# Attention with a mixture of experts: where in a step the expert products stand

## The diff under test

Inside a step, the expert work that TensorE did behind the second pair of scores and maxima is done behind the fourth, just ahead of the values. ScalarE's copies and the gating move with it, behind the fourth exponential; the copy of the down product goes from the fourth exponential of an even step to the first of the odd step after. VectorE's first product of a tile moves from behind the third maximum to behind the fourth.

```diff
 # ScalarE
-                        if h == 1 and k is not None:
+                        if h == 3 and k is not None:
                             if s % 2:
                                 gating(k)
                                 if k + 1 < MOE_TILES:
                                     copy_x(k + 1)
                             elif k:
                                 copy_h(k - 1)
-                        if h == 3 and k and s % 2 == 0:
+                        if h == 0 and k and s % 2:
                             copy_y(k - 1)
 # VectorE
                         ring((n, s, h))
-                        if k is not None and s % 2 and h == 2:
+                        if k is not None and s % 2 and h == 3:
                             silus(k)
 # TensorE
                         ring((n, s, h))
                         if h == 1 and (n, s) == (FIRST_MOE - 1, NS - 1):
                             turn_x(0)
-                        if h == 1 and k is not None:
+                        if h == 3 and k is not None:
                             if s % 2 == 0:
                                 if k:
                                     turn_h(k - 1)
```

## The computation

```
x  = L0_attn_idx                      # 4 x 1024 x 256, float32
xn = layernorm(x)
q, k, v = xn @ Wq + bq, xn @ Wk + bk, xn @ Wv + bv      # 16 heads of 16
attn = softmax(causal(q k^T / 4)) v   # per head, 1024 x 1024
a  = attn @ Wo + bo
# mixture of experts: top 2 of 8, by softmax over the two router logits
for e in range(8):
    g, u = clip(silu(xn @ Wg[e]), -7, 7), xn @ Wu[e]
    moe += ((g * u) @ Wd[e]) * w_e
out = x + a + moe
```

## The kernel as it stood

| | |
|---|---|
| median of three runs | 1129.33 us |
| profiled execution, its own time | 1130.81 us |
| span of its trace | 1129.1 us |
| TensorE products, busy | 982.0 us (87%) |
| VectorE busy | 610.4 us (54%) |
| ScalarE busy | 516.8 us (46%) |
| GpSimd busy | 299.4 us (27%) |
| mean granted TensorE clock | 0.832 |

### Profiler output for the unedited kernel

The page is one execution under the profiler, slowest core; times in us unless marked ns, Lnnn a source line. Parts: engine busy times, 40 slices in busy tenths (PEclk is TensorE's granted clock), DMA queues, the critical chain, the costliest instruction groups (busy, mean ns, idle before and its releaser), DMA issues. The chain is left out here.

```text
span 1129.1 us, 18077 instructions
## 1 busy us (share of the span) xinstructions
PE 982.0 (87%) x5810; PEld 542.5 (48%) x5810; DVE 610.4 (54%) x1257; ACT 516.8 (46%) x1206; POOL 299.4 (27%) x402
## 2 busy tenths in 40 slices
PE   0888429899999999999999999999999999982665
PEld 0677315445454545445454545455454545432554
DVE  5776647554545455565556555555656565111444
ACT  1323100354444355565556565556556565761222
POOL 5110000334353522222122212212221222222444
PEclk9999755565555579999999999999999999995556
DMA  6899489344536251515334251515244211114675
GB/s 180 287 342 313 154 111 246 124 127 114 127 109 127 90 99 49 90 39 86 68 66 82 47 90 45 89 45 89 56 74 76 54 40 38 49 33 148 207 222 172
DMA packets 101089, 129.92 MB, mean 115 GB/s; under 512 B 29584, under 2 KB 75920, under 8 KB 101008
## 3 DMA queue, kind: packets, MB, share of 16 engines
q1 hardware_dynamic: 87824, 97.34, 38.1%
q0 software_dynamic: 8960, 27.34, 7.1%
q10 hardware_dynamic: 4224, 4.19, 1.1%
HBM read 71.61 MB, written 56.69 MB: 114 GB/s over the span
## 5 line engine op out<-in xcount | busy, mean ns | idle before, releaser
L748 ACT ACTIVATE prob<-ps_s 128x512 f32<-128x512 f32 (+3 forms) x768 | 345.6, 490 | 291.5 <-PE ps_s L884 283.3
L776 DVE TENSOR_REDUCE neg_max<-ps_ring 128x1 f32<-128x512 f32 (+2 forms) x448 | 277.4, 649 | 193.5 <-PE ps_ring L857 105.8
L853 PE MATMUL ps_ring<-k_stack,q_stack 48*128 48x512 f32 (+3 forms) x768 | 315.7, 492 | 35.1 <-DMA k_stack<-parts_scratch 25.0
L884 PE MATMUL ps_s<-q_stack,k_stack 50*128 50x512 f32 (+3 forms) x768 | 298.1, 469 | 4.4 <-DMA q_stack<-max_part 3.5
L884 PEld LDWEIGHTS ps_s<-q_stack,k_stack 50*128 50x128 f32 x768 | 143.5, 215 | 172.3 <-issue 116.9
L693 POOL TENSOR_SCALAR_AFFINE_SELECT prob<-prob 128x512 f32<-128x512 f32 x128 | 80.9, 632 | 508.9 <-ACT prob L748 508.8
L898 PE MATMUL ps_o<-prob,v_ext 128*32 128x512 f32 (+3 forms) x1536 | 191.8, 577 | 0.0
L853 PEld LDWEIGHTS ps_ring<-k_stack,q_stack 48*128 48x128 f32 x768 | 147.1, 219 | 79.4 <-DVE neg_max L776 34.1
L776 DVE TENSOR_REDUCE neg_late<-ps_ring 128x1 f32<-128x512 f32 (+2 forms) x192 | 110.2, 599 | 83.7 <-PE ps_ring L857 81.9
L915 PE MATMUL ps_gu<-we,sx 128*128 x288 | 155.2, 621 | 0.0
L857 PE MATMUL ps_ring<-mask_of,mask_row 64*128 64x64 bf16 x1024 | 119.7, 214 | 0.0
(11 more groups left out here) (134 smaller groups left out, 980.5 us busy)
## 6 DMA issues: line engine op xcount, KB each, us to landing
q_stack<-parts_scratch SPq DMA_DIRECT2D x96, 128.0 KB
k_stack<-parts_scratch SPq DMA_DIRECT2D x96, 128.0 KB
slots_scratch<-we POOLq DMA_DIRECT2D x8, 1156.5 KB, 8.7
slot_in<-slots_scratch SPq DMA_DIRECT2D x72, 128.5 KB, 2.1
parts_scratch<-qk_hi SPq DMA_DIRECT2D x32, 256.0 KB, 3.6
parts_scratch<-qk_lo SPq DMA_DIRECT2D x32, 256.0 KB, 3.7
rows<-xn_scratch SPq DMA_DIRECT2D x32, 256.0 KB, 3.1
y_in<-y_scratch SPq DMA_DIRECT2D x32, 256.0 KB, 2.9
```

Of the source, the lines that this page charges most:

```text
L748: nc.scalar.activation(prob[:, s % P_SETS, h, :w], ps_s[:, U % S_BANKS, :w], ACT.Exp, scale=SCALE).then_inc(exp_done, 1)
L776: return nc.vector.tensor_reduce(dst, src, AX.X, ALU.max, negate=True)
L853: last = nc.tensor.matmul(ps_ring[:, slot, w * r:w * (r + 1)], q_stack[rows_a, n % STACKS, p0 + r, P * j:P * (j + 1)], k_stack[rows_a, n % ...
L884: nc.tensor.matmul(ps_s[:, U % S_BANKS, :w], k_stack[rows_a, n % STACKS, p, P * i:P * (i + 1)], q_stack[rows_a, n % STACKS, p, first:first ...
```

## A guess before measuring

TensorE was taken as the bound in the stage with the expert tiles. Ring waits of 39 + 13 + 9 = 61 us, less 30 us of lost waits, gave 31 us slower: 1160 us, range 1138 to 1188.

## Timing with the edit

Run time went up by 5.8%.

The changed kernel takes 1196.07 us (median of four, 1190.2 to 1198.77) against 1130.44 us in the same session: ratio 1.0576, 95% interval 1.0527 to 1.0626. It is slower by 66 us; the prediction had 31.

A forecast was written before the change was run, and what follows sets the result against it.

The forecast's parts named there:

- The main cause: Four unbroken pairs: third maximum waits for the first to be reduced, fourth for the second; 61 us over the expert stage.
- Loss per wide step: Steps with four maxima from group 4 on: 0.95 us more at plain 512 columns, 0.6 with masks, 0.4 at 384.
- The waits that were to go: After the break of values, which gains the products: waits for the exponential and VectorE go, 30 us credited over 612 us.
- Moving the output copy: On ScalarE: moving the copy frees ScalarE, which is not the bound; no time credited.
- The rival way: Saved half-height to full-height changes, 0.2 us at each of 140 breaks, plus waits worth 55 us: about 1110 us; faster 0.13.

## Looking back

### Why the prediction was too small

The main cause is the one that the prediction named: with four pairs of scores and maxima in a row, TensorE outruns VectorE and waits for a slot of the two-slot ring. Before, two pairs took 0.67 us and VectorE 1.29 us for their two maxima, and a break of products gave it the time. After, in a plain 512-column step, the third maximum starts at 1.32 us, the fourth at 1.92 and the products at 2.35, and the step takes 4.18 us in place of 3.17. Undoing the change in the steps with four maxima alone gave 1127.81 us, no loss at all; with it kept there too the kernel took 1196.07. Breaking the run with the values in place of the products gave 1155.17. With the maxima taken over a quarter of the columns in both kernels ("short maxima"), the cost of the change in the stage with experts fell from 63.0 to 26.5 us.

The Trainium skill says this in general, in "TensorEngine Tiling (Array Packing)", section "Performance Considerations": tiling speeds up TensorE but not the emptying of PSUM, which may become the bottleneck after a fourfold speed-up. The trace agrees, at two tiles: scores and maxima run on opposite halves of the rows, two pairs in 0.67 us, and VectorE needs 1.29 us to read two slots.

The prediction failed in its sum, at three steps: the price of a wide step was too small, the steps without maxima were charged nothing, and the clock was taken to stay full. A group has twelve steps, 0 to 11: eight wide ones (384 or 512 columns, four maxima each) and four narrow ones (two maxima). Point by point:

- Loss per wide step: mis-sized. The prediction had 0.95 us for plain 512-column steps, 0.6 with masks, 0.4 at 384 columns: 5.8 us a group. On steps that did not wait for VectorE before, the change cost 1.01 us (step 9, plain), 0.56 and 0.83 (steps 4 and 5, masked) and 0.67 (step 1, 384 columns). The other four did wait; against the unchanged kernel with short maxima, where they do not, they cost 1.00, 1.02 and 1.00 (steps 0, 10 and 11, plain) and 0.79 (step 6, 384 columns). Together that is 6.9 us a group: right within a tenth for plain steps, and not much over half of the cost at 384 columns.
- The waits that were to go: the size was nearly right, by luck. The prediction credited 30 us, or 2.5 a group, from 23.3 us of weight loads waiting for the exponential and 14 us for VectorE over 400 us. The waits for VectorE were worth something: with short maxima the unchanged kernel's step 6 went from 5.55 to 4.75 us and step 10 from 4.75 to 3.97, and steps 0 and 11 gained 0.20 and 0.12. With the 0.11 us that each of four narrow steps gained by the change, that is 2.35 us a group. But the waits for the exponential gave nothing back. By the trace all of them, 41.6 us in the stage, lay under products that were still running, and the same gap can stand there when nothing is waited for. So it is behind the values of step 9, in the kernel before:

```profile
704.45 0.64 PE L898 MATMUL ps_o<-prob,v_ext 128*32 128x256 f32 x8
...
705.01 0.18 PEld L884 LDWEIGHTS ps_s<-q_stack,k_stack 50*128 50x128 f32 x1 [0.41 <-ACT prob L748]
```

and at the same place in the changed kernel:

```profile
678.66 0.18 PEld L884 LDWEIGHTS ps_s<-q_stack,k_stack 50*128 50x128 f32 x1 [0.41 <-issue]
```

With short maxima this wait of the unchanged kernel even rose, from 41.6 us to 57.4 over the stage (total, times, longest), while the stage became 20.4 us shorter (601.6 to 581.2).

```profile
PEld ps_s L884 <- ACT prob L748: 57.4, 92, 0.8
```

- Net per full group: 55.85 - 51.30 = 4.55 us, where the prediction's terms make 5.8 - 2.5 = 3.3. Over the steps with maxima, in groups 4 to 14, that is some 13 us too little, most of it the price of the wide steps.
- The steps without maxima, the whole last group and the last three steps of the one before: nothing was charged, and a share of the credit, 3 us, was given to them. They lost 6.1 and 2.1 us, so the prediction had 11 us too little here. Four scores in a row also outrun the three score banks, and the fourth waits for the first exponential, as the timeline of a step of the changed kernel's last group shows (start, duration, engine, operation, idle before):

```profile
1064.37 0.73 PE L884 MATMUL ps_s<-q_stack,k_stack 50*128 50x512 f32 x3
1064.90 0.60 ACT L748 ACTIVATE prob<-ps_s 128x512 f32<-128x512 f32 x1 [2.75 <-PE ps_s L884]
...
1065.55 0.50 PE L884 MATMUL ps_s<-q_stack,k_stack 50*128 50x512 f32 x1 [0.45 <-ACT prob L748]
```

With exponentials over a quarter of the columns the last group got 2.9 us back. In the full groups this wait hides behind that for the ring: the same run took 1190.94 us, and its groups 5 and 6 did not gain.

- The clock: not in the prediction. Five falls to half in step 4, 1.6 us each, 8 us.
- Moving the output copy was priced at nothing, and rightly: it stayed moved in the kernel that took 1127.81 us.
- The rival way, a gain from fewer changes between half-height and full-height products worth 0.2 us a break: the narrow steps gained 0.11 us each. That may be this gain; no run separates it from others, and in any case it is a sixth of what a wide step lost on average, 0.62 us net.

31 us, and 13 for the steps with maxima, 11 for those without, and 8 for the clock make the 63 that the stage lost. Measured are 66 in the median. In the two traces the rest stands outside the stage with experts: group 4 began 2.4 us later in the changed kernel, in groups whose code the change does not touch, and what follows the last score took 2.5 us more. Where group 4 begins differs from run to run anyway: 403.0 and 409.0 us in the kernels with the values moved and with the wide steps undone, whose code up to there is the same.

What stays open: why the clock falls in some groups and not in others (TensorE was busy for all of the 6.9 us ahead of step 4 in a group with and in one without a fall), and how much of the 26.5 us left with short maxima is the slots' round trip. A third slot would tell; no run has one.

### What to carry to other kernels

When work of the bounding engine is gathered into one run, count what it fills per run against the slots that another engine has to empty: the break that looks like an interruption may be the time in which the consumer catches up. Price it as the consumer's pace from the third fill on, and check each kind of step by itself, as the same move gained 0.11 us where a step has two maxima and lost up to 1.01 where it has four. Price the steps in which that consumer has nothing to do as well: another ring, here the score banks, can take its place. Before waits are credited as a gain, see what ran meanwhile: 41.6 us of a weight load's waits lay under running products. But the idle time of the engine is not the price either: TensorE stood idle for 0.16 us in step 6 and 0.20 in step 10, and with short maxima these steps became 0.80 and 0.78 us shorter.

### What was not expected of the hardware

- The granted clock fell inside a stage that kept TensorE busy. In the changed kernel it was busy 95.35 of 100 us against 98.68 before, its waits for VectorE were 0.8 us at the longest, and the clock fell to 1.2 GHz five times, always in step 4; what makes it fall was not tried. With the exponentials over a quarter of the columns it fell again in four of the same five groups. With the maxima over a quarter of the columns, in both kernels, it did not fall in this stage. The Trainium skill, "TensorE: Matmul & The Clock Gate", section "A second HAM failure mode: psum-queue depth-cycling", describes a kernel in which short idle moments between groups of products make the clock swing between its two levels. No run here shows that this is what happened: the swing is there, but around the fall shown TensorE was busy for 6.90 of the 6.90 us ahead of the step and for 7.15 of the step's 7.20.
- The groups ahead of the experts sped up with a faster VectorE, and the clock rose there. From 210 to 370 us the unchanged kernel ran at a granted clock of 0.52 with TensorE busy 159.48 of 160 us; with short maxima at 0.70 and busy 149.02, and group 4 began 36.4 us earlier (406.3 to 369.9).
